# Softmax denominators summed onto all partitions by TensorE, their reciprocals taken there by VectorE, and squares of q and k accumulated by ScalarE

**Profile.** How to read it: one execution, slowest core, us unless ns; L and a number is a source line. 1 busy time by engine, 2 the same in 40 slices (tenths; PEclk the granted TensorE clock), 3 DMA queues, 4 the chain that set the end, 5 groups by cost and what they waited for, 6 DMA issues and landing times. The chain is left out here.

```text
span 2175.7 us, 37789 instructions
## 1 busy us (share of the span) xinstructions
PE 1989.5 (91%) x12417; PEld 1722.3 (79%) x12417; DVE 1250.6 (57%) x2597; ACT 900.0 (41%) x1694; POOL 459.3 (21%) x804
## 2 busy tenths in 40 slices
PE   5997699999999999999999995999969999999960
PEld 4875588888888888888888875988768998999850
DVE  4997355555555555555555553545256676667635
ACT  2453233333343333333333332422156666666620
POOL 2555111111111111111101102212622111211126
PEclk9998799999999999999999995999979999999985
DMA  4343412111111011111110105562087777777738
GB/s 116 128 144 111 144 35 68 61 41 67 36 66 67 34 67 64 38 67 48 53 67 34 67 6 155 166 204 66 20 251 223 231 227 229 222 232 227 229 98 265
DMA packets 149023, 254.21 MB, mean 117 GB/s; under 512 B 43808, under 2 KB 97184, under 8 KB 143856
## 3 DMA queue, kind: packets, MB, share of 16 engines
q1 hardware_dynamic: 125840, 197.86, 28.7%
q0 software_dynamic: 14496, 40.03, 6.9%
q10 hardware_dynamic: 8640, 15.73, 1.9%
HBM read 201.55 MB, written 52.01 MB: 117 GB/s over the span
## 5 line engine op out<-in xcount | busy, mean ns | idle before, releaser
L613 POOL TENSOR_TENSOR rs<-var,aminus_half 128x4 f32<-128x4 f32 (+2 forms) x128 | 129.1, 1009 | 935.7 <-DVE var L916 935.7
L730 PE MATMUL proj_ps<-aw_hi,hn 128*128 (+2 forms) x768 | 248.9, 406 | 19.4 <-DVE aw_lo L899 16.9
L730 PE MATMUL proj_ps<-aw_hi,o_t 128*128 (+3 forms) x768 | 250.8, 408 | 2.3 <-DVE o_t L951 2.3
L1830 PE MATMUL egu_ps<-ext_hi,ew_hi 128*128 128x256 f32 x840 | 239.0, 285 | 4.0 <-DVE ext_lo L1893 4.0
L1830 PE MATMUL egu_ps<-ext_hi,ew_lo 128*128 128x256 f32 x840 | 235.7, 281 | 0.0
L1830 PE MATMUL egu_ps<-ext_lo,ew_hi 128*128 128x256 f32 x840 | 235.6, 280 | 0.0
L730 PE MATMUL kv_ps<-aw_hi,hn 128*92 (+1 forms) x1024 | 191.9, 285 | 3.9 <-DVE aw_lo L899 3.9
L730 PEld LDWEIGHTS proj_ps<-aw_hi,hn 128*128 128x128 f32 (+1 forms) x768 | 136.7, 187 | 47.1 <-issue 20.7
L1830 PEld LDWEIGHTS egu_ps<-ext_hi,ew_hi 128*128 128x128 f32 x840 | 159.0, 189 | 15.1 <-issue 10.6
L1878 DVE TENSOR_TENSOR ew_lo<-eraw,ew_hi 128x896 fp32r<-128x896 f32 x120 | 130.7, 1089 | 64.5 <-ACT ew_hi L1764 64.5
L730 PEld LDWEIGHTS proj_ps<-aw_hi,o_t 128*128 128x128 f32 (+1 forms) x768 | 134.9, 185 | 33.6 <-DVE o_t L951 2.6
(11 more groups left out here) (216 smaller groups left out, 4804.8 us busy)
## 6 DMA issues: line engine op xcount, KB each, us to landing
hn<-normed_t SPq DMA_DIRECT2D x32, 1472.0 KB, 7.1
eraw<-in_L_ffn_w SPq DMA_DIRECT2D x120, 224.0 KB, 2.9
eraw<-in_L_ffn_w SPq DMA_DIRECT2D x120, 192.0 KB, 3.3
eraw<-in_L_ffn_w SPq DMA_DIRECT2D x90, 256.0 KB, 3.6
routed_out<-y ACTq DMA_DIRECT2D x60, 256.0 KB, 3.3
sxt<-normed_t SPq DMA_DIRECT2D x8, 1472.0 KB, 7.7
normed_t<-ht POOLq DMA_DIRECT2D x16, 512.0 KB, 4.0
normed_t<-fht SPq DMA_DIRECT2D x16, 512.0 KB, 4.1
```

Source lines behind the costliest of these rows:

```text
L613: pool.tensor_tensor(rs[0:R, s, :], var[0:R, s, :], minus_half[0:R, :], ALU.pow)\
L730: mm = pe.matmul(out, lhs, rhs, start=start and n == 0, stop=stop and n == len(pairs) - 1)
L1830: mm = pe.matmul(gu_ps[:, m, k, :], lhs, rhs[:, i, c, :], start=c == 0 and q == 0, stop=c == KC - 1 and q == 2)
```

**Timings so far.**

| what | us |
|---|---|
| median of three runs (lowest to highest) | 2177.27 (2175.94 to 2178.63) |
| span of the profiled execution | 2175.7 |
| PE, DVE, ACT, POOL busy in the whole span | 1989.5, 1250.6, 900.0, 459.3 |
| the four transposes of `spread`, start of the first to end of the last (at 704.94 us) | 0.48 |
| a TENSOR_TENSOR of VectorE on 368 columns (`probs_low`, `divide`, `out_low`) | 0.53 to 0.54 |
| the same on 512 columns (`normalise`) | 0.69 |
| the reduction in `sums` | 0.685 |
| a cast or copy of ScalarE on 368 columns | 0.46 to 0.50 |
| `square` on 128x512 | 0.594 |
| the power on GpSimd (`rs`) | 1.01 |

**Computes.**

```python
def _qk_norm(a):
    var = jnp.mean(jnp.square(a), axis=-1, keepdims=True)
    return a * jax.lax.rsqrt(var + EPS)                  # per head, 128 wide
q = jnp.einsum('btc,chd->bthd', x_q, Wq)                 # 16 heads of 128
k = jnp.einsum('btc,chd->bthd', x_q, Wk)                 # 4 heads of 128
v = jnp.einsum('btc,chd->bthd', x_q, Wv)
q, k = _qk_norm(q), _qk_norm(k)
k, v = jnp.repeat(k, 4, axis=2), jnp.repeat(v, 4, axis=2)
logits = jnp.einsum('bqhd,bkhd->bhqk', q, k) * D ** -0.5
attn = jax.nn.softmax(logits, axis=-1)
out = jnp.einsum('bhqk,bkhd->bqhd', attn, v).reshape(B, Tq, -1) @ Wo
```

**Modification.** The eight two-column matmuls for each group, which put sums on the key partitions as columns, and the four transposes that spread their reciprocals, go. Two matmuls with an all-ones 92x128 stationary operand and 368 columns write every denominator to all 128 partitions. VectorE takes the reciprocal of 128x368 elements instead of 92x4, straight into `rden`, and ScalarE's copy of `rden` goes. `divide` waits for that reciprocal. ScalarE's `square` becomes four instructions, one for each head's 128 columns, each with an accumulated sum as a second output; VectorE's reduction goes.

```diff
-        ones = sb("ones", [GT, 2], F32R)
-        rden_col = sb("rden_col", [GT, REP])
+        ones = sb("ones", [GT, P], F32R)
...
                 def square(s):
                     act.wait_ge(raw_done, 4 * f + s + 1)
                     if s or not first_step(front):
-                        act.wait_ge(summed, 4 * f + s)
-                    else:
+                        act.wait_ge(squared, 4 * f + s)
+                    if not first_step(front):
+                        act.wait_ge(var_ready, 4 * (f - 1) + s + 1)
+                    elif s == 0:
...
-                        act.activation(squares[0:ROWS[j], :], proj_ps[0:ROWS[j], j % 2, :], ACT.Square)\
-                            .then_inc(squared, 1)
+                    R = GT if s == K else ROWS[TILE_AT[s]]
+                    for n in range(REP):
+                        raw = kv_ps[0:GT, n, 0:HD] if s == K else \
+                            proj_ps[0:R, TILE_AT[s] % 2, n * HD:n * HD + HD]
+                        taken = act.activation(squares[0:R, n * HD:n * HD + HD], raw, ACT.Square,
+                                               accum_out=ssq[0:R, s, n:n + 1])
+                    taken.then_inc(squared, 1)
...
-                def take_reciprocals(g):
-                    act.wait_ge(rden_spread, 4 * r + g + 1)
-                    if g or not first_step(rear):
-                        act.wait_ge(o_norm_ready, 4 * r + g)
-                    act.copy(rden[:], den_ps[:, 0:REP * GT]).then_inc(rden_taken, 1)
...
-                    for n in range(REP):
-                        head = slice(n * GT, n * GT + GT)
-                        mm = products(den_ps[0:GT, REP * GT + 2 * n:REP * GT + 2 * n + 2],
-                                      ((hi[:, head], ones[:]), (lo[:, head], ones[:])), True, True)
-                    mm.then_inc(den_done, 1)
+                    products(den_ps[:, 0:REP * GT], ((ones[:], hi), (ones[:], lo)), True, True).then_inc(den_done, 1)
...
-                def spread(g):
-
-                    pe.wait_ge(rden_ready, 4 * r + g + 1)
-                    for n in range(REP):
-                        mm = pe.transpose(den_ps[:, n * GT:n * GT + GT],
-                                          rden_col[:, n:n + 1].broadcast_to([GT, P]), ident[0:GT, 0:GT])
-                    mm.then_inc(rden_spread, 1)
...
                 def sums(s):
...
-                    dve.tensor_reduce(ssq[0:R, s, :], squares[0:R, :].rearrange("p (h d) -> p h d", h=REP), AX.X,
-                                      ALU.add).then_inc(summed, 1)
-                    dve.wait_ge(summed, 4 * f + s + 1)
...
                 def reciprocals(g):
                     dve.wait_ge(den_done, 4 * r + g + 1)
                     if g or not first_step(rear):
-                        dve.wait_ge(rden_spread, 4 * r + g)
-                    dve.reciprocal(rden_col[:], den_ps[0:GT, REP * GT:REP * GT + 2 * REP:2]).then_inc(rden_ready, 1)
+                        dve.wait_ge(o_norm_ready, 4 * r + g)
+                    dve.reciprocal(rden[:], den_ps[:, 0:REP * GT]).then_inc(rden_ready, 1)
...
                 def divide(g):
                     dve.wait_ge(pv_done, 4 * r + g + 1)
-                    dve.wait_ge(rden_taken, 4 * r + g + 1)
+                    dve.wait_ge(rden_ready, 4 * r + g + 1)
```

More of the change, by code:

```diff
@@ L491, in attend @@
         squared = sem("squared")
-        summed = sem("summed")
         var_ready = sem("avar_ready")
@@ L508, in attend @@
         rden_ready = sem("rden_ready")
-        rden_spread = sem("rden_spread")
-        rden_taken = sem("rden_taken")
         o_norm_ready = sem("o_norm_ready")
@@ L691, in step @@
                     exponent(2)
-                    take_reciprocals(0)
                     out_high(0)
                     exponent(3)
-                    take_reciprocals(1)
                     out_high(1)
@@ L699, in step @@
                 if rear:
-                    take_reciprocals(2)
                     out_high(2)
@@ L705, in step @@
                 if rear:
-                    take_reciprocals(3)
                     out_high(3)
@@ L849, in step @@
                     keys_values(0, range(0, 1))
-                if rear:
-                    spread(0)
                 if front:
@@ L859, in step @@
                     keys_values(2, range(0, 1))
-                if rear:
-                    spread(1)
                 if front:
@@ L868, in step @@
                     query(1, range(0, 2))
-                if rear:
-                    spread(2)
                 if front:
@@ L876, in step @@
                     turn(0)
-                if rear:
-                    spread(3)
                 if front:
```

**Predicted.** The prediction took TensorE to bound the attention: 6.5 us of waits against 2.4 us gained, 4 us for each of 32 steps, 130 us slower. It predicted 2300 us, range 2225 to 2375 us.

**Outcome.** New time over old: 1.031, so slower.

The changed kernel takes 2244.05 us (median of four runs, 2242.07 to 2246.79), against 2177.95 us for the kernel before on the same chip: a ratio of 1.031, with a 95% interval of 1.029 to 1.032. It is slower by 66 us.

A forecast was written before the change was run, and what follows sets the result against it.

The forecast's parts named there:

- What bounds the attention: Attention: TensorE, busy 924 of 930 us, sets the pace; what leaves its stream is gained, new waits are lost.
- The work that leaves TensorE: TensorE's stream in the attention: small matmuls and transposes go, two wide matmuls enter; about 0.6 us a group, 75 us gained.
- The length of the reciprocal: VectorE's reciprocal on 368 columns: about 2.4 us, extrapolated at 6.2 ns for each further element.
- The waits: TensorE's new waits before three groups and the output projection: 6.5 us a step, 4 us net of the gain.
- some 22 us: VectorE in the attention: works some 22 us of a step of about 33 us, so not full, but in order.
- ScalarE's squares: Squares accumulated on ScalarE: four short instructions for one of 0.59 us and a reduction of 0.69 us, taken as even.
- The rival: VectorE's wide reciprocal takes about 0.55 us, no wait arises and the gain stays: 2105 us; chance of faster 0.08.

The follow-up runs named there:

- the denominators' part alone: The changed kernel with the squares as before, one ScalarE instruction on all columns and VectorE's reduction: 2269.50 us, 1.042 of the kernel before.

**Why the prediction was right in its direction and 56 us too high.**

The main cause of the 66 us: VectorE's reciprocal of 128x368 elements takes 2.46 us, where the instruction on 92x4 took 0.18 us, and it stands in the chain that must end before TensorE may sum the next group or start the output projection. With a multiplication by a constant, of 0.54 us, in its place, and all else as in the change, the kernel took 2121.0 us instead of 2244.1.

**What bounds the attention.** The prediction said that TensorE sets the pace, so that what leaves its stream is gained and what it waits is lost. This was right. The difference of the two profiled spans, 69.5 us, is the sum of three terms: 130.3 us more waits for VectorE, about 80 us less work on TensorE, and about 19 us of slower clock (estimated in the last section).

**The work that leaves TensorE.** Forecast at 0.6 us a group, some 75 us. The run with the short multiplication gives 80 us (56.7 us between spans, plus 24 us of waits that it still has), so the term was right. TensorE's busy time in the whole span agrees: it went from 1989.5 to 1930.2 us, 59.3 us less, although the slower clock adds about 19 us to it.

**The length of the reciprocal.** Forecast at 2.4 us from a line through two far smaller reciprocals, 179 ns at 4 elements and 303 ns at 24. It measured 2.457 us. From 4 to 368 elements that is 6.26 ns an element, as the 6.2 ns between the two small ones. The Trainium skill, page "VectorE: DVE Perf Modes", section "First, the fixed hardware budget", says that the reciprocal runs as an iterative divide "with a repeat count of 8"; it gives no time for an element. The trace agrees in so far as an element of a reciprocal costs about six times that of VectorE's TENSOR_TENSOR (about 1.1 ns, from 0.69 us on 512 and 0.53 us on 368 columns). If the count is read as cycles for an element, then at the 0.96 GHz of the same page's "Specifications" an estimate is 8.3 ns. The 6.26 ns measured are six such cycles, and the measurement decides.

**The waits.** Forecast at 6.5 us a step; 4.1 us more than before were measured. This is the term that was mis-sized. The forecast's own sum, 2177 us and 130 us, is 2307 us, which it gave as 2300. Against that sum the waits were (6.5 − 4.1) × 32, or 77 us, too many and the gain 5 us too small, while about 19 us of slower clock that was not forecast go the other way: 63 us in all, and 2244 us. That the time lies inside the stated range of 2225 to 2375 us is in part luck: without the slower clock it would have been about 2225 us, its lower end.

The forecast had waits of 1.7, 0.4 and 2.1 us before the second, third and fourth group and 2.3 us before the output projection. The trace has about 1.1, none, 1.3 and 1.7 to 1.8 us. The third group, the fourth, and the output projection of one step (start and duration in us; in brackets the idle time before and what ended it, L911 being the divide and L916 the low part of the output):

```profile
733.03 0.40 PE L718 MATMUL den_ps<-p_hi,ones 92*128 92x368 f32 x1
...
738.14 0.41 PE L718 MATMUL den_ps<-p_hi,ones 92*128 92x368 f32 x1 [1.26 <-DVE scratch L911]
...
744.56 0.72 PE L718 MATMUL proj_ps<-aw_hi,o_t 128*128 x2 [1.81 <-DVE o_t L916]
```

For the second group the difference can be followed. From the first group's first matmul to the end of its divide the forecast reckoned 5.8 us (1.7 to the start of the reciprocal, then 2.4, 0.7, 0.5 and 0.5), and 4.3 us of TensorE's own work in that time. That leaves 1.5 us, not the 1.7 us that it names. The trace has 5.44 us (723.05 to 728.49) and 4.3 us. Two things made the chain shorter than the sum of its parts. VectorE's instructions follow each other more closely than their durations: normalise, the low part of the probabilities and the divide, 0.63, 0.53 and 0.53 us long, start 0.54 and 0.45 us apart, so from the start of the reciprocal to the end of the divide it is 3.90 us and not the 4.15 us of the four durations. And the reciprocal starts 1.54 us after the group's first matmul, as the accumulated squares are ready sooner: from the start of ScalarE's square to the start of the variance it was 1.35 us before and is 1.18 us now. For the other three waits the forecast gives no working, so which of its parts were too long there stays open.

**Order against amount.** VectorE is 68% busy in the attention (631 of 930 us), so it has room, as the prediction said. Its "some 22 us" of a step was a little low: the numbers it used (18 us busy before, less four reductions of 0.69 and four reciprocals of 0.18, plus four of 2.4) give 24 us, and 23.7 us were measured in a step of 34.9 us. What counts is what stands ahead of the divide. With the divide moved right behind its reciprocal and no instruction made shorter, the kernel took 2187.1 us, 57 us less.

**ScalarE's squares.** Taken as even, and the prediction was nearly right. Alone in the kernel before they brought 6.5 us. Beside the long reciprocal they are worth more: without them the change took 2269.5 us, 25 us more than with them. VectorE's reduction of 0.69 us then stands ahead of three of the four reciprocals; TensorE waited 15 us longer, and the trace has nine more stretches at half clock, about 14 us by the estimate of the last section.

**The rival.** The strongest way to a faster kernel was a reciprocal that costs 0.55 us like other instructions of 368 columns, at 2105 us. With a multiplication of 0.54 us in the reciprocal's place the kernel took 2121 us. So this way was priced nearly rightly, 16 us too low: it took no wait to arise, and 24 us more of them were left than in the kernel before. The long reciprocal is what kept it from happening.

**What to carry to other kernels.**

Before an element-wise operation is widened from a few elements to many so as to save another engine work, take its cost per element from two sizes of that same operation in the trace: a reciprocal has 6.3 ns an element here, where a multiplication of 368 elements takes 0.54 us in all. When the engine that sets the pace waits for another engine's in-order stream, the price is the length of the chain up to the release less the pacing engine's own work in that time; the other engine's busy share, 68% here, did not show it. And order the waiting engine's inputs first: the same instructions with the releasing one moved ahead of those that can wait gave 57 us of the 66 us back.

**What the runs showed of the hardware.**

**Waits of one to two microseconds can also cost clock.** In the kernel before, the granted clock of the attention is 1.00 from 350 to 1280 us. In the changed kernel the trace has twelve stretches at half clock (1.2 GHz) between 390 and 1285 us. The first output projection of two successive steps, with the granted clock ahead of the two DMA columns:

```profile
709.60:712.53 2.93, 2.88 (x13) 2.31 (x14) 2.31 (x5) 1.10 (x5) 1.01 (x1) 1.00 0.00 0
744.50:749.00 4.50, 4.44 (x12) 3.44 (x13) 2.23 (x5) 1.02 (x4) 1.01 (x1) 0.62 0.00 0
```

Both follow a wait of about 1.7 to 1.8 us. The second has a mean clock of 0.62, and the same work took 4.44 us instead of 2.88. Twelve times 1.56 us are 19 us, an estimate. With the denominators' part alone and longer waits (152 us in all) there are 21 such stretches between 287 and 1350 us. With the divide moved ahead (90 us of waits, the longest between 300 and 1250 us 1.6 us, where it was 2.0 us in the changed kernel) and with the multiplication (31 us) there are none between 300 us and the last steps of the attention, in which the clock falls in every kernel (in the one before from 1298 us). What decides whether a step meets one was not tried, and the two steps shown look alike up to the wait.

**Accumulating on ScalarE adds an instruction.** Each of the four squares is an activation and a read of the accumulator, as the groups of the changed kernel show (count, busy us, mean ns, idle before; 600 to 900 us, forms kept apart):

```profile
L647 ACT ACTIVATE scratch<-proj_ps 128x128 f32<-128x128 f32 x64 | 16.8, 275 | 11.5 <-PE proj_ps L718 11.5
...
L647 ACT ACTIVATION_READ_ACCUMULATOR scratch<-proj_ps 128x1 f32 x64 | 13.1, 205 | 0.0
```

They overlap: a head's activation starts about 0.25 us after the one ahead of it, not 0.48 us. So four heads take little more than 1.1 us, against 1.28 us for one activation on 512 columns (0.594) and the reduction (0.685). ScalarE itself works longer than before; what is saved is VectorE's time.
